# Folding an expert bias into the up weights of a mixture-of-experts kernel, and moving one PSUM copy between engines

### What does this kernel compute?

```python
x = x + conv_ref(_ln_c(x), Wq, bq, Wk, bk, Wv, bv, Wr, br)
t = x as tokens                                  # 4096 x 128
n = _ln_t(t)                                     # (t - mean) / sqrt(var + eps), no weight, no bias
logits = n @ Wg;  top_w = softmax(top_2(logits))
h = n @ W1[e]                                    # 128 -> 384
g = n @ W3[e] + b3[e]
out = sum over the two experts of top_w * ((silu(h) * g) @ W2[e])
t = t + out
```

### What was edited?

Channel 127 of each normalised row is no longer written by ScalarE; VectorE sets it to 1.0 once in both row buffers. As the row sums to zero, the weights are remade to suit: TensorE multiplies each raw up weight by `elim` (row `m` becomes `W[m] - W[127]`, row 127 becomes zero) and adds `b3` into row 127 of the `W3` part. ScalarE rounds and VectorE splits these from PSUM. Most fillers go, the experts are spread over iterations -1 to 3, the conversion of constants on VectorE moves from the start to iteration -1, several calls of ScalarE and VectorE in iterations below 0 change places, and `copy_act_t` goes from VectorE to ScalarE. A memset of `b3_parts` on GpSimd and 16 small DMAs are gone.

```diff
-            return {-1: (0,), 0: (1, 2), 1: (3, 4), 2: (5, 6, 7)}.get(i.n, ())
+            return {-1: (None, 0), 0: (1, 2), 1: (3, 4), 2: (5, 6), 3: (7, None)}.get(i.n, (None, None))
+        def up_banks(e):
+            return (bank[4], bank[5]) if e % 2 == 0 else (bank[6], bank[7])
...
@@ tensor
+            def remake_up(e):
+                pe.wait_ge(early_in if e < LOADED_FIRST else late_in, EXPERT_LOADS)
+                pe.wait_ge(elim_ready, 1)
+                pe.wait_ge(b3_in, 16)
+                at_least(pe, up_lo_ready, e - 1)
+                h, g = up_banks(e)
+                nc.tensor.matmul(h[:, 0:F], elim[:], w_raw[:, e, 0, :], start=True, stop=True)
+                nc.tensor.matmul(g[:, 0:F], elim[:], w_raw[:, e, 1, :], start=True, stop=False)
+                nc.tensor.matmul(g[:, 0:F], b3_row[:, e, :], b3_in8[:], start=False, stop=True).then_inc(up_ps, 1)
...
-                last = nc.tensor.matmul(o, xs_hi[s.par][:], w[1], start=False, stop=(j == 0))
-                if j == 1:
-                    last = nc.tensor.matmul(o, ones_row[:], b3_parts[:, ds(e, 1), :].rearrange("p a f -> p (a f)"),
-                                            start=False, stop=True)
-                last.then_inc((h_ps, g_ps)[j], 1)
+                nc.tensor.matmul(o, xs_hi[s.par][:], w[1], start=False, stop=True).then_inc((h_ps, g_ps)[j], 1)
...
@@ tensor, transpose_act
                 else:
+                    pe.wait_ge(act_ready, s.n + 1)
                     pe.wait_ge(act_t_ready, s.n)
...
@@ tensor, iteration (fillers were 4, 3, 3, 6, 3 in iterations -1 to 3, and 10 at the start)
-                warm_up = -1 <= i.n < FIRST_STEP
+                warm_up = 0 <= i.n < FIRST_STEP
+                middle, end = experts_of_step(i)
...
                 if warm_up:
-                    keep_busy(3)
+                    at_least(pe, up_lo_ready, 2 * i.n)
+                    keep_busy(4)
...
-                if warm_up:
-                    keep_busy(6)
+                if middle is not None:
+                    remake_up(middle)
...
+                if end is not None:
+                    remake_up(end)
-            pe.wait_ge(dve_consts, 2)
-            keep_busy(10)
+            pe.wait_ge(dve_consts, 1)
+            keep_busy(14)
...
@@ scalar
             def round_weights(e):
-                act.wait_ge(early_in if e < LOADED_FIRST else late_in, EXPERT_LOADS)
-                nc.scalar.activation(w_up[:, e, :, 0, :], w_raw[:, e], ACT.Copy).then_inc(up_hi_ready, 1)
+                act.wait_ge(up_ps, e + 1)
+                for j in range(2):
+                    last = nc.scalar.activation(w_up[:, e, j, 0, :], up_banks(e)[j][:, 0:F], ACT.Copy)
+                last.then_inc(up_hi_ready, 1)
...
+            def copy_act_t(s):
+                act.wait_ge(actt_ps, s.n + 1)
+                at_least(act, y_ps, s.n - 1)
+                nc.scalar.activation(act_t[s.par][:], act_t_of(s), ACT.Copy).then_inc(act_t_ready, 1)
...
                 if s.has(-3):
                     scale_result(s.shift(-3))
+                if s.has(-2):
+                    copy_act_t(s.shift(-2))
...
@@ vector
-            dve.wait_ge(pool_consts, POOL_CONSTS)
-            nc.vector.tensor_copy(iota_e[:], iota_ei[:])
...
+            def convert_consts():          # called in iteration -1
+                dve.wait_ge(pool_consts, POOL_CONSTS)
+                nc.vector.tensor_copy(iota_e[:], iota_ei[:])
...
+                nc.vector.memset(row_buf[0][:, :, :, C - 1], 1.0)
+                nc.vector.memset(row_buf[1][:, :, :, C - 1], 1.0)
+                nc.vector.tensor_scalar(elim[:], ident[:], ident[:, P - 1:P], None, ALU.subtract)
...
             def split_up(e):
                 dve.wait_ge(up_hi_ready, e + 1)
-                nc.vector.tensor_tensor(w_up[:, e, :, 1, :], w_raw[:, e],
-                                        w_up[:].bitcast(F32)[:, e, :, 0, :], ALU.subtract).then_inc(up_lo_ready, 1)
+                for j in range(2):
+                    last = nc.vector.tensor_tensor(w_up[:, e, j, 1, :], up_banks(e)[j][:, 0:F],
+                                                   w_up[:].bitcast(F32)[:, e, j, 0, :], ALU.subtract)
+                last.then_inc(up_lo_ready, 1)
...
-                if s.has(-2):
-                    copy_act_t(s.shift(-2))
...
-                for e in weights:
-                    if e != weights[0]:
+                for e in (before, middle):
+                    if e is not None:
                         split_up(e)
...
@@ gpsimd
-            nc.gpsimd.memset(b3_parts[:].bitcast(F32), 0.0).then_inc(pool_steps, 1)
```

More of the change, by code:

```diff
@@ L117, in build @@
         b3_in8 = sb("b3_in8", [E, F])
-        b3_hi = sb("b3_hi", [E, F], F32R)
-        b3_lo = sb("b3_lo", [E, F], F32R)
-        b3_parts = sb("b3_parts", [P, E, F], F32R)
+        elim = sb("elim", [P, P])
+        b3_row = sb("b3_row", [E, E, P])
         eps = sb("eps", [P, 2, TPU])
@@ L238, in build @@
         late_in = sem("late_in")
-        b3_hi_ready = sem("b3_hi_ready")
-        b3_lo_ready = sem("b3_lo_ready")
-        b3_ready = sem("b3_ready")
+        elim_ready = sem("elim_ready")
+        up_ps = sem("up_ps")
         up_hi_ready = sem("up_hi_ready")
@@ L454, in _ @@
                 sp.dma_start(sorted_rows[first:first + P, :], pad_rows[:, E + i, :]).then_inc(pads_in, 16)
[L457 to L461, removed]
             def load_rows(s):
@@ L524, in mean_of_wg @@
                 pe.wait_ge(small_in, 16 * 3)
+                pe.wait_ge(dve_consts, 2)
                 nc.tensor.matmul(bank[6][:, 0:E], mean_of, wg[:], start=True, stop=True).then_inc(wg_mean_ps, 1)
@@ L627, in rank, with keep_busy @@
                 last.then_inc(rank_ps, 1)
-            def keep_busy(n, o=bank[4]):
+            def remake_up(e):
[7 more added lines that the diff above has]
+                nc.tensor.matmul(g[:, 0:F], b3_row[:, e, :], b3_in8[:], start=False, stop=True).then_inc(up_ps, 1)
+            def keep_busy(n, o=bank[7]):
                 for _ in range(n):
@@ L702, in turn @@
                     pe.wait_ge(down_in, 16 * KF)
-                    pe.wait_ge(b3_ready, 16 * 2 * E)
                 if s.has(-2):
@@ L734, in iteration @@
                         load_experts(p)
-                if warm_up:
-                    keep_busy(4)
                 turn(slot_of_turn(i, 1))
@@ L751, in iteration @@
                 turn(slot_of_turn(i, 3))
[L752 to L755, removed]
                 turn(slot_of_turn(i, 4))
@@ L767, in iteration @@
                     transpose_xn(later)
-                if warm_up:
-                    keep_busy(3)
+                if i.n == -1:
+                    weights_product()
                 turn(slot_of_turn(i, 6))
@@ L773, in iteration @@
                     project_kv(later)
-            pe.wait_ge(dve_consts, 2)
-            keep_busy(10)
+                if i.n == -2:
+                    logits_of_weights()
+                if end is not None:
+                    remake_up(end)
+            pe.wait_ge(dve_consts, 1)
+            keep_busy(14)
             pe.wait_ge(pool_consts, POOL_CONSTS)
@@ L867, in normalise_t @@
                     last = nc.scalar.activation(
-                        row_buf[u.par][:, t, :, 0:C],
-                        x1_all[:, ds(u.n * TPU + t, 1), :].broadcast_to([P, K, C]),
+                        row_buf[u.par][:, t, :, 0:C - 1],
+                        x1_all[:, ds(u.n * TPU + t, 1), 0:C - 1].broadcast_to([P, K, C - 1]),
                         ACT.Identity, bias=shift[:, 1, t:t + 1], scale=rstd[:, 1, t:t + 1])
@@ L873, in round_weights @@
             def round_weights(e):
-                act.wait_ge(early_in if e < LOADED_FIRST else late_in, EXPERT_LOADS)
-                nc.scalar.activation(w_up[:, e, :, 0, :], w_raw[:, e], ACT.Copy).then_inc(up_hi_ready, 1)
-            def round_b3():
-                act.wait_ge(b3_in, 16)
-                nc.scalar.activation(b3_hi[:], b3_in8[:], ACT.Copy).then_inc(b3_hi_ready, 1)
+                act.wait_ge(up_ps, e + 1)
+                for j in range(2):
+                    last = nc.scalar.activation(w_up[:, e, j, 0, :], up_banks(e)[j][:, 0:F], ACT.Copy)
+                last.then_inc(up_hi_ready, 1)
             def rough_rstd(m):
@@ L926, in iteration @@
                 later, new, old = i.shift(2), i.shift(1), i.shift(-1)
-                weights = experts_of_step(i)
+                middle, _ = experts_of_step(i)
+                _, before = experts_of_step(old)
                 turn(slot_of_turn(i, 0))
@@ L934, in iteration @@
                     rough_rstd(later)
+                if i.n < 0 and exists(later):
+                    normalise_x(later)
+                if i.n == -2:
+                    copy_wq()
+                    copy_wr_t()
                 if exists(new):
                     exp_kv(new)
+                if i.n == -1:
+                    copy_xnt(later)
```

(77 more changed lines are left out.)

### What does the profiler show before the change?

How to read it: one execution, slowest core, us unless ns; L and a number is a source line. 1 busy time by engine, 2 the same in 40 slices (tenths; PEclk the granted TensorE clock), 3 DMA queues, 4 the chain that set the end, 5 groups by cost and what they waited for, 6 DMA issues and landing times.

```text
span 312.6 us, 6759 instructions
## 1 busy us (share of the span) xinstructions
PE 257.9 (83%) x1688; PEld 218.2 (70%) x1688; DVE 197.9 (63%) x812; ACT 149.3 (48%) x406; POOL 138.5 (44%) x151
## 2 busy tenths in 40 slices
PE   0899898977299999699998957989999999999200
PEld 0356564554289889598887946879999999999200
DVE  5554858888447765867566585776555555555742
ACT  1475474945365586376458326633443443443100
POOL 8000017666307626724772772577444344334500
PEclk9969969979579999999999999999999999999855
DMA  4799101111124201132210112323331221019187
GB/s 118 253 293 270 22 1 44 45 51 35 43 63 112 63 17 45 51 78 81 78 59 27 44 51 78 95 80 112 84 88 52 54 69 45 29 36 288 38 265 272
DMA packets 32248, 28.36 MB, mean 91 GB/s; under 512 B 5658, under 2 KB 30052, under 8 KB 32212
## 3 DMA queue, kind: packets, MB, share of 16 engines
q1 hardware_dynamic: 25120, 16.85, 19.5%
q0 software_dynamic: 4320, 8.92, 8.6%
q10 hardware_dynamic: 2772, 2.17, 2.1%
HBM read 15.89 MB, written 12.01 MB: 89 GB/s over the span
## 4 chain that ended last, share of the span: by engine, by line
PE 60%; DVE 18%; issue 8%; DMA 6%; POOL 4%; ACT 3%; SPq 1%; DVEq 0%; POOLq 0%; ACTq 0%
PE bank L674 13%; PE bank L664 7%; PE bank L645 7%; PE bank L646 6%; PE bank L647 6%; PE bank L633 5%; DMA both<-result_rows 3%; PE bank L649 3%; PE bank L640 2%; POOL sorted_rows L1383 2%; PE bank L600 2%; PE bank L563 2%; DVE stats L1029 2%; DVE act_rows L1261 1%; PE bank L591 1%
## 5 line engine op out<-in xcount | busy, mean ns | idle before, releaser
L1390 POOL DMA_INDIRECT result_rows<-ys,xs x71 | 69.2, 975 | 73.6 <-ACT ys L910 61.9
L1383 POOL DMA_INDIRECT sorted_rows<-row_buf,position x64 | 63.0, 984 | 82.4 <-ACT row_buf L867 43.7
L910 ACT ACTIVATE ys<-bank,xs 128x128 f32<-128x128 f32 x71 | 26.0, 367 | 84.0 <-PE bank L674 84.0
L674 PE MATMUL bank<-w_down,act_t 128*128 x426 | 59.6, 276 | 4.2 <-ACT ys L910 4.2
L674 PEld LDWEIGHTS bank<-w_down,act_t 128*128 128x128 f32 x426 | 53.1, 192 | 5.4 <-issue 5.4
L645 PE MATMUL bank<-w_up,xs_hi 128*128 x142 | 54.4, 383 | 0.0
L1261 DVE TENSOR_TENSOR act_rows<-both,bank 128x384 f32<-128x384 f32 x71 | 38.9, 548 | 18.4 <-PE bank L649 17.1
L1254 DVE TENSOR_TENSOR xs_lo<-bank,xs_hi 128x128 fp32r<-128x128 f32 x71 | 20.6, 290 | 46.6 <-ACT xs_hi L898 46.4
L646 PE MATMUL bank<-w_up,xs_lo 128*128 x142 | 48.2, 339 | 0.0
L647 PE MATMUL bank<-w_up,xs_hi 128*128 x142 | 48.0, 338 | 0.0
L664 PE MATMUL bank<-ident,act_rows 128*128 128x128 f32 x213 | 36.1, 279 | 10.0 <-DVE act_t L1267 9.3
(11 more groups left out here) (160 smaller groups left out, 360.5 us busy)
## 6 DMA issues: line engine op xcount, KB each, us to landing
xs<-sorted_rows SPq DMA_DIRECT2D x71, 65.0 KB, 1.8
both<-result_rows SPq DMA_DIRECT2D x16, 256.0 KB, 4.5
x_all<-x_dram SPq DMA_DIRECT2D x8, 256.0 KB, 3.3
out_dram<-both ACTq DMA_DIRECT2D x8, 256.0 KB, 4.4
both<-L_ffn_W_dram SPq DMA_DIRECT2D x2, 960.0 KB, 8.4
w_down<-L_ffn_W_dram SPq DMA_DIRECT2D x3, 512.0 KB, 10.3
both<-L_ffn_W_dram SPq DMA_DIRECT2D x2, 576.0 KB, 5.3
result_rows<-ys,xs POOLq DMA_INDIRECT x71, 2.3
```

What stands on the lines that cost most here:

```text
L674: last = nc.tensor.matmul(bank[4][:, 0:C], act_t[s.par][:, k * P:(k + 1) * P], w_down[:, ds(e, 1), k * C:(k + 1) * C].rearrange("p a c -> ...
L1383: nc.gpsimd.indirect_dma_start(out=sorted_rows.ap(), out_offset=bass.IndirectOffsetOnAxis(ap=position[u.par][:, c:c + 1], axis=0), in_=row ...
L1390: nc.gpsimd.indirect_dma_start(out=result_rows.ap(), out_offset=bass.IndirectOffsetOnAxis(ap=xs[s.ring][:].bitcast(I32)[:, DEST:DEST + 1], ...
```

### What were the times without the change?

| what | value |
|---|---|
| time, median of 3 runs (lowest to highest) | 313.33 us (312.4 to 313.88) |
| the profiled execution: its time, its span in the trace | 314.3 us, 312.6 us |
| mean granted TensorE clock over the span | 0.927 of full speed |
| busy: PE, DVE, ACT, POOL | 257.9, 197.9, 149.3, 138.5 us |
| bias product of `g` (line 649), 71 instructions | 23.9 us, 337 ns each |
| fillers of `keep_busy` (line 633), 105 instructions | 33.3 us |
| float32 product of 512 columns (line 546), from 15 to 85 us | 12 instructions, 700 ns each, two a product |
| `split_up` on DVE (line 1147), from 15 to 85 us | 8 instructions, 937 ns each |

### What did the forecast say?

TensorE was taken to bound the last loop. From 313.3 us, 5.9 for the last loop, 5 for the woven iterations and 5 for the lead were subtracted, giving about 297.4 us, range 291 to 304.5 us.

### Faster or slower?

The edit saved 2.8% of the run time.

The changed kernel takes 305.33 us (median of 4 runs, 303.49 to 306.40) beside 313.61 us for the kernel before in the same session: a ratio of 0.9719, interval 0.9679 to 0.9760. It is faster by 8 us where 16 were forecast, and the time lies just above the range of 291 to 304.5 us. The profiled execution took 306.4 us, with a span of 304.7 us and a mean granted clock of 0.912.

The account below looks back on a forecast made before the run.

Parts of the forecast that it names:

- the lead: From the start to the first sorted row (slot 0): fewer fillers and no early conversion, against remade experts, save 5 us net.
- The last loop: From 211 to 289 us: TensorE alone sets the end; removing the bias product saves 5.9 us, about 0.18 us a slot.
- The woven iterations: From 86 to 211 us, 38 slots: product removed and copy moved off VectorE, taken together as 5 us saved.
- The product: In the woven iterations, 38 slots without the bias product are worth at most 6.8 us.
- the copy's move: In the woven iterations: VectorE sheds 38 copies of 0.55 us, shortening waits on its gate and statistics; ScalarE gains 19 us.
- The delay behind ScalarE's table loads: In the woven iterations, the 19 us ScalarE gains delay silu after each table load; no separate size given.
- the conversion and most fillers leave the chain: At the lead's start, VectorE's 2.6 us conversion and most fillers, 4.25 and 4.17 us behind it, leave the chain.
- mostly replace fillers while VectorE chooses experts: In the lead, eight remade experts of about 3 us each mostly replace fillers, but part will show.

### Why was the prediction half wrong?

The main cause of the measured gain is the bias product that TensorE no longer runs in each of the 71 slots, together with the copy that VectorE no longer runs. With a product of the same shape put back, the kernel took 315.5 us beside 315.0 for the kernel before: nothing of the 8 us was left. With the copy alone put back on VectorE it took 312.0 us, a ratio of 0.992 in place of 0.972. The step that failed is the lead, forecast 5 us shorter and measured 3.5 us longer; these 8.5 us are the whole miss. In it the remakes were expected mostly to take the place of fillers, and those at the end of an iteration did not.

- **The last loop stays bound by TensorE and saves 5.9 us.** Right: 5.8 us, 2.16 us a slot after 2.34, and the chain there is still TensorE's almost alone. ScalarE had room for the copy, at 0.48 us.
- **The woven iterations save 5 us.** The sum was right (5.0 us), its parts were mis-sized. The product was put at 6.8 us at most and the copy's move at a benefit to VectorE against a delay to ScalarE. So that the sum came out is in part luck. Put back alone into the changed kernel, the product costs 3.4 us there and the copy on VectorE 7.5. They do not add up to 5.0, because each is worth more once the other is gone: without the product but with the copy on VectorE these iterations took 124.8 us, 2.4 more than in the kernel before, and TensorE waited 14.2 us for the copy there and not 9.3. The delay behind ScalarE's table loads that the prediction named is there too: at one of them TensorE idled 2.44 us for the copy (0.62 us, and 0.92 for ScalarE's scaled rows, with the copy on VectorE), and a short stretch at the lower clock followed, with a step of 6.5 us from one slot to the next where the kernel before took 5.0. A second such stretch made a step of 4.8 us out of 3.0. What brings them about is open: with the copy on VectorE and without the product two such stretches stand at nearly the same slots. What the copy did on VectorE is seen in the timeline: it stood behind the counting of rows, and TensorE idled 2.05 us for it. The Trainium skill, "TensorE: Matmul & The Clock Gate", section "Architectural detail: the array is 16× 32×32, not 1× 128×128", calls the queues of ScalarE and VectorE strictly first in, first out; the trace agrees, with those 2.05 us.
- **In the lead the conversion and most fillers leave the chain.** Right at the start: the first statistics begin 3.3 us earlier, and the first transposes of probs 1.7 us, as the first remake already stands ahead of those (at 24.2 us; with the even remakes moved, at 19.6). Later 8.3 us went between the transposes of probs and the attention products, where fillers fell from 10 to 7 an iteration and the clock was higher.
- **The remakes "mostly replace fillers while VectorE chooses experts".** This failed. A remake was put at about 3 us and took 2.4, so its size is not the fault. The step holds for the odd experts, which are remade in the middle of an iteration, in three iterations of four: there TensorE would wait for VectorE in any case. The even ones are remade at its end, on TensorE's queue ahead of the transposes that open the next iteration. There TensorE first waits for VectorE's split, behind the choice of experts, to free the banks (0.9 to 1.2 us), and then works 2.4 us, while ScalarE waits 4.1 to 4.4 us for the transposes. From the attention products to the next transposes an iteration took 9.1 to 9.4 us in place of 4.8; the one iteration with no remake at its end took 5.9. With the even remakes cut to two short products (their weights left out) that way fell by 1.9 us each time, the lead became 4.2 us shorter, and the kernel took 302.6 us; with only the split moved earlier it fell by 1.2 to 1.4 us, and the lead by 2.8. Both together were not run, so it is not shown that they give back all 8.5 us.
- **What the prediction left out is TensorE's clock.** It counted fillers as cost alone. This is not why the lead failed, as its clock rose, from 0.87 in the kernel before to 0.93 from 26 to 85 us; but it sets what can be won back. With the odd remakes thinned in the same way the kernel grew to 317.6 us, the granted clock from 26 to 85 us fell to 0.74, and the even remakes ran at the lower of the two levels (1.2 and 2.4 GHz) in part. Filling the place with products that compute nothing brought it to 306.5 us. So the odd remakes cost next to nothing where they stand, and some work of TensorE is needed there. Thinning or moving the even ones also went with a lower clock in the lead, 0.85 and 0.77; that this took back part of their gain is not shown by a run of its own. The Trainium skill, "TensorE: Matmul & The Clock Gate", section "Loop structure matters more than you think", says: "Whether your matmuls stay warm is determined by **your loop nest**". The runs agree, if staying warm is read as keeping the higher clock: the same program with one place emptied or filled differs by 11 us, at a mean granted clock of 0.866 to 0.876 or of 0.904 to 0.918.

### What carries over to other kernels?

Ask of new work on an engine not only how long it takes but what stands behind it in the same queue and what it must wait for: the same 2.4 us were hidden in the middle of three iterations, and with their wait they made the way to the next one over 3 us longer at the end (9.1 us in place of 5.9). A copy that feeds the limiting engine belongs on an engine whose queue reaches it early, even if that engine then becomes busier; look also for the places where the new queue is the late one, as behind a table load here. Before removing filler or idle-time work from TensorE, read the granted clock of that stretch, and try the removal alone.

### What did the runs show of the hardware?

- Less work on TensorE made the kernel slower: 305.3 us with all remakes, 317.6 us with the four odd ones thinned, 306.5 us with the time filled by eleven bfloat16 products each.
- A float32 product of 384 columns took 0.65 us in the chain of the lead (`L636` at 38.36 us). A bfloat16 one of as many columns was issued 0.17 us after the one before (37.30 and 37.47 us in the timeline with the even remakes thinned). The Trainium skill, "FP8 and Floating Point Precision", section "TensorE Precision Notes", gives float32 four passes through the array; the two measured lengths, nearly four to one, agree.
- ScalarE copied 128x384 float32 from PSUM in 484 ns, VectorE in 551 ns.
